# Experts' second products laid out by tokens and weighed on VectorE, and the order of four sequences written out as a string

### What is the reference?

```python
combined = jnp.concatenate([nx, evidence, anchor], axis=-1)
router_probs = jax.nn.softmax(combined @ router_W + router_b, axis=-1)
h = jax.nn.silu(jnp.einsum('btc,ecr->bter', combined, e_w1) + e_b1)
expert_out = jnp.einsum('bter,erh->bteh', h, e_w2) + e_b2
routed = jnp.sum(expert_out * router_probs[..., None], axis=-2)
g = jax.nn.sigmoid(jax.nn.silu(combined @ gate_w1 + gate_b1) @ gate_w2 + gate_b2)
refined_delta = g * (routed @ out_w + out_b)
return x + refined_delta
```

### Which lines change?

In the mixture layer, the second products of each expert are made with the hidden values as the stationary operand, 128 tokens at a time, so that each expert's output leaves as tokens by features, in a PSUM bank of its own. VectorE multiplies it by the probability of its token, a scalar per partition, and adds it to a sum in SBUF. GpSimd starts that sum with the biases weighed by the probabilities (`expert_bias`). The transposes of the probabilities, their spreading over the partitions, the weighing of the hidden values and the bias product are gone. The gate is transposed in place of the gated result, and VectorE does the gating in the last step. The order of all steps is no longer picked greedily: each letter of the string `MERGE` names the stream whose next step follows (a to d the four chains, e the tables, the others the attention streams of each sequence). The table of durations, which still serves the choice of banks and the filler products of the setup, has new numbers.

```diff
-    experts = of(s, ("router",), ("router_exp",), ("gate_h",), ("router_probs",), ("expert_h", 0), ("probs_t",), ("expert_h", 1), ("weigh", 0),
-                 ("expert_h", 2), ("expert_h", 3), ("weigh", 1), ("route", 0), ("expert_h", 4), ("expert_h", 5), ("weigh", 2), ("route", 1),
-                 ("gate",), ("route", 2), ("routed",))
+    experts = of(s, ("router",), ("router_exp",), ("gate_h",), ("router_probs",), ("expert_bias",), ("expert_h", 0), ("expert_h", 1), ("expert_h", 2),
+                 ("route", 0), ("expert_h", 3), ("expert_h", 4), ("route", 1), ("expert_h", 5), ("gate",), ("route", 2))
...
+MERGE = ("acacaeaecaaacaaaecaabaaaeeeaaacacceaeacecbbcceeceacaebcegcgggcgaaggbeggfccgfafaggaaahcahggahgahgifgccghhgigghigcffghgfcg"
...
+         "ccccdadcdcccddcddddddcbdbdd")
...
-            best = None
-            left = [sum(map(len, stream.values())) for stream in streams]
...
-                    key = at[0] - EAGER[name] - URGE[lane][phase[lane] if name == "chain" else CORE_PHASE[items[0][2]] if name != "tables" else 0] - min(FAIR * max(0, left[lane] - min(left)), CAP)
...
+        streams = [deque(items) for items in chains + [tables()]] + [deque() for _ in range(4 * LANES)]
+        for letter in MERGE:
+            n = ord(letter) - ord("a")
+            self.marks(streams, n, True)
+            item = streams[n].popleft()
             self.run(item)
-            if item[1] in CLOSING:
-                phase[item[0] % LANES] = min(phase[item[0] % LANES] + 1, 7)
             if item[1] == "pv" and item[2] in SELF and item[3:] == (HG - 1, TB - 1):
                 del self.taken["values"]
             if item[1] == "exp" and item[2] in SELF and item[4] == pairs(item[2]) - 1:
...
-        gt, ro = ([u[s][:, i, :] for s in range(B)] for i in range(2))
+        gt, sum_t = ([u[s][:, i, :] for s in range(B)] for i in range(2))
...
+                def expert_bias(k, s):
+
+                    pool.wait_ge(dve_done, count("dve", (s, "router_probs")))
+                    pool.wait_ge(act_done, count("act", (s, "l1_probs_t")))
+                    tmp = blocks(sum_t[s][:, :])
+                    for e in range(E):
+                        by_token = prob[s][:, :, e:e + 1].to_broadcast([P, TB, D])
+                        ins = pool.tensor_tensor(tmp if e else xn[s][:, :, :], e2b[:, e:e + 1, :].to_broadcast([P, TB, D]), by_token, ALU.mult)
+                        link(pool, pool_link, n, ins)
+                        if e:
+                            ins = pool.tensor_tensor(xn[s][:, :, :], xn[s][:, :, :], tmp, ALU.add)
+                            if e < E - 1:
+                                link(pool, pool_link, n, ins)
+                    ins.then_inc(pool_done, 1)
...
-                def probs_t(k, s):
-                    act.wait_ge(pe_done, count("pe", k))
-                    act.activation(prob_t[s][:, :], bank(k)[0:E, :], ACT.Identity).then_inc(act_done, 1)
...
-                        dve.tensor_copy(e2b[:, :], bank(k)[0:E, 0:D]).then_inc(dve_done, 1)
+                        dve.tensor_copy(e2b[:, :, :], blocks(bank(k)[:, 0:E * D], E)).then_inc(dve_done, 1)
...
-                def weigh(k, s, e):
+                def route(k, s, e):
 
                     dve.wait_ge(pe_done, count("pe", k))
-                    dve.wait_ge(act_done, count("act", (s, "expert_h", 2 * e + 1)))
-                    for c in range(2):
-                        h = hid[s][:, 2 * e + c, :]
-                        ins = dve.tensor_tensor(h, h, bank(k)[:, :], ALU.mult)
+                    if e == 0:
+                        dve.wait_ge(pool_done, count("pool", (s, "expert_bias")))
+                    else:
+                        dve.wait_ge(dve_done, count("dve", (s, "route", e - 1)))
+                    b = blocks(bank(k)[:, :])
+                    for t in range(TB):
+                        ins = dve.scalar_tensor_tensor(xn[s][:, t, :], b[:, t, :], prob[s][:, t, e:e + 1], xn[s][:, t, :], ALU.mult, ALU.add)
                     ins.then_inc(dve_done, 1)
 
-                def routed(k, s):
-                    dve.wait_ge(pe_done, count("pe", (s, "route", E - 1)))
-                    dve.wait_ge(act_done, count("act", (s, "gate")))
-                    dve.scalar_tensor_tensor(ro[s][:, :], gt[s][:, :], 1.0, bank((s, "route", 0))[:, :], ALU.add, ALU.mult).then_inc(dve_done, 1)
-
                 def l1_add(k, s):
 
                     dve.wait_ge(pe_done, count("pe", k))
-                    dve.scalar_tensor_tensor(x[s][:, :, :], blocks(bank(k)[:, :]), 0.5, x[s][:, :, :], ALU.mult, ALU.add).then_inc(dve_done, 1)
+                    dve.wait_ge(dve_done, count("dve", (s, "route", E - 1)))
+                    do(dve.scalar_tensor_tensor(blocks(sum_t[s][:, :]), blocks(bank(k)[:, :]), 1.0, xn[s][:, :, :], ALU.add, ALU.mult))
+                    dve.scalar_tensor_tensor(x[s][:, :, :], blocks(sum_t[s][:, :]), 0.5, x[s][:, :, :], ALU.mult, ALU.add).then_inc(dve_done, 1)
...
-                        pe.matmul(b[0:E, 0:D], e_b2[:, :], w_out[:, :], start=True, stop=False)
-                        ins = pe.matmul(b[0:E, 0:D], ones[0:1, 0:E], rows[0:1, R_OUT, :], start=False, stop=True)
+                        for e in range(E):
+                            pe.matmul(b[:, e * D:(e + 1) * D], bvb[:, 3 + e, :], w_out[:, :], start=True, stop=False)
+                            ins = pe.matmul(b[:, e * D:(e + 1) * D], ones[0:1, :], rows[0:1, R_OUT, :], start=False, stop=True)
...
-                def probs_t(k, s):
-                    b = free_bank(pe, k)
-                    pe.wait_ge(dve_done, count("dve", (s, "router_probs")))
-                    for t in range(TB):
-                        ins = pe.transpose(b[0:E, t * P:(t + 1) * P], prob[s][:, t, :], ident[:, :])
-                    ins.then_inc(pe_done, 1)
-
-                def weigh(k, s, e):
-
-                    b = free_bank(pe, k)
-                    pe.wait_ge(act_done, count("act", (s, "probs_t")))
-                    pe.matmul(b[:, :], pick[:, e, :], prob_t[s][:, :], start=True, stop=True).then_inc(pe_done, 1)
-
                 def gate(k, s):
                     b = free_bank(pe, k)
                     pe.wait_ge(act_done, count("act", (s, "gate_h")))
                     pe.matmul(b[:, :], w_g2[:, :], gh[s][:, :], start=True, stop=True).then_inc(pe_done, 1)
 
                 def route(k, s, e):
-                    b = free_bank(pe, k) if e == 0 else bank((s, "route", 0))
-                    if e == 0:
-                        pe.matmul(b[:, :], e2b[:, :], prob_t[s][:, :], start=True, stop=False)
-                    pe.wait_ge(dve_done, count("dve", (s, "weigh", e)))
-                    for i in (2 * e, 2 * e + 1):
-                        ins = pe.matmul(b[:, :], w_e2o[:, i, :], hid[s][:, i, :], start=False, stop=(i == 2 * E - 1))
+                    b = free_bank(pe, k)
+                    pe.wait_ge(act_done, count("act", (s, "expert_h", 2 * e + 1)))
+                    for t in range(TB):
+                        for c in range(2):
+                            ins = pe.matmul(b[:, t * D:(t + 1) * D], hid[s][:, 2 * e + c, t * P:(t + 1) * P], w_e2o[:, 2 * e + c, :],
+                                            start=(c == 0), stop=(c == 1))
                     ins.then_inc(pe_done, 1)
 
                 def l1_add(k, s):
                     b = free_bank(pe, k)
-                    pe.wait_ge(dve_done, count("dve", (s, "routed")))
+                    pe.wait_ge(act_done, count("act", (s, "gate")))
                     for t in range(TB):
-                        ins = pe.transpose(b[:, t * P:(t + 1) * P], ro[s][:, t * P:(t + 1) * P], ident[:, :])
+                        ins = pe.transpose(b[:, t * P:(t + 1) * P], gt[s][:, t * P:(t + 1) * P], ident[:, :])
```

More of the change, by code:

```diff
@@ L19 @@
+from collections import deque
 from contextlib import ExitStack
@@ L225 @@
+TILE = {("max", 0): (.226, 1.28), ("max", 3): (.226, 1.135), ("exp", 0): (.46, .922)}
+TILE_HOLDS = {"max": (.154, .71), "exp": (.235, .91)}
+LANDED = {"load": 2.5, "store": 2.2, "part1_out": 2.4, "parts_out": (2.2, 2.6), "stack": (4.1, 2.7), "ctx_out": 2.7, "mask_swap": 2.5, "ctx_stack": 2.5, "max_rows": 1.95}
+MOVES = {"load": .3, "store": .9, "part1_out": 1.2, "parts_out": (1.2, 2.4), "stack": (1.4, .7), "ctx_out": 1.2, "mask_swap": .7, "ctx_stack": .8, "max_rows": .1}
 LOADED = {"w_ada": 0., "w_mod": 3., "trig": 4., "mask": 6., "setup": 9., "late": 13.}
-LINK = {"pe": .35, "act": .22, "dve": .2, "pool": .15, "sp": 0.}
+LINK = {"pe": .215, "act": .2, "dve": .18, "pool": .11, "sp": .05}
@@ L229 @@
 NEVER = 1e9
-ROW_MODES = {"pv": 1, "max": 2, "exp": 2, "weigh": 4}
-SWITCH = .1
-WARM, WARM_FIRST = .22, 24
[L233 to L236, removed]
[3 rows of a table removed]
[L240 to L243, removed]
@@ L244 @@
-SAME = 0.00436
-CLOSING, CORE_PHASE = ("attn_out", "mlp_add", "l1_add"), {0: 0, 1: 1, 2: 4, 3: 5, 4: 6}
-FAIR, CAP = 0.0017697, 52.10127
```

(89 more changed lines are left out.)

40 lines of the change are left out of this document (18 added, 22 removed), and 3 rows, old and new, of the table URGE.

### What does the profiler show before the change?

One profiled execution on the slowest core, in us unless ns is written; L12 is line 12 of the kernel. 1 busy time (PEld: TensorE's weight loads), 2 busy tenths in 40 slices (PEclk: granted clock), 3 DMA queues, 4 the chain that ended last, 5 costly groups with the idle time before them and its releaser, 6 DMA issues.

```text
span 920.6 us, 16312 instructions
## 1 busy us (share of the span) xinstructions
PE 819.0 (89%) x5802; PEld 336.4 (37%) x5802; DVE 639.9 (70%) x1661; ACT 507.6 (55%) x671; POOL 178.7 (19%) x444
## 2 busy tenths in 40 slices
PE   7878989997888998899999998998878999999788
PEld 7653323323223234444444434322332232323333
DVE  5868988996868855543453545689888888786532
ACT  0113655654546676673537363267566776876663
POOL 0312012012110222200030323122224021112300
PEclk7977999998989999999999898899999999999989
DMA  9153112212331302000020217014325041212301
GB/s 326 67 138 70 40 49 84 54 53 70 73 88 36 73 3 73 3 7 0 1 70 8 69 42 172 3 41 113 69 59 134 28 100 32 70 42 60 72 3 35
DMA packets 69603, 58.22 MB, mean 63 GB/s; under 512 B 23479, under 2 KB 66563, under 8 KB 69252
## 3 DMA queue, kind: packets, MB, share of 16 engines
q1 hardware_dynamic: 68200, 55.27, 23.5%
q10 hardware_dynamic: 1324, 1.92, 0.6%
HBM read 31.17 MB, written 24.49 MB: 60 GB/s over the span
## 4 chain that ended last, share of the span: by engine, by line
PE 60%; DVE 20%; ACT 7%; issue 5%; DMA 3%; SPq 1%; POOL 1%; ACTq 0%; DVEq 0%; POOLq 0%
PE pv_bank L1619 13%; DVE bank L1334 7%; PE bank L1562 5%; ACT pr L1085 5%; PE bank L1712 3%; PE bank L1678 3%; DVE mx L1337 3%; PE bank L1725 3%; PE bank L1599 3%; PE bank L1679 3%; PE bank L1730 3%; PE bank L1589 3%; PE bank L1531 2%; DVE mx L1339 2%; PE bank L1644 2%
## 5 line engine op out<-in xcount | busy, mean ns | idle before, releaser
L1085 ACT ACTIVATE pr<-bank 128x1024 f32<-128x1024 f32 (+1 forms) x352 | 340.6, 1023 | 119.6 <-PE bank L1594 78.3
L1334 DVE CUSTOM_DVE_ANT_0 bank<-bank,mask_q 128x512 f32<-128x512 f32 x256 | 169.1, 720 | 29.5 <-PE bank L1562 29.2
L1337 DVE TENSOR_REDUCE mx<-bank 128x2 f32<-128x1024 f32 x128 | 153.0, 1221 | 34.0 <-PE bank L1562 32.7
L1619 PE MATMUL pv_bank<-pr,va 128*32 128x512 f32 x1024 | 137.4, 614 | 0.0
L1562 PE MATMUL bank<-ks,qs 49*128 49x512 bf16 x512 | 96.3, 401 | 25.5 <-issue 8.0
L1339 DVE TENSOR_REDUCE mx<-bank 128x8 f32<-128x616 f32 x96 | 72.9, 793 | 28.0 <-PE bank L1568 27.7
L983 POOL CAST mp<-mx 128x16 bf16<-128x16 f32 x80 | 15.9, 199 | 351.1 <-DVE mx L1334 162.0
L1562 PEld LDWEIGHTS bank<-ks,qs 49*128 49x128 bf16 x512 | 23.6, 94 | 123.7 <-issue 49.3
L1589 PE MATMUL bank<-qs,ks 52*64 52x512 bf16 x512 | 55.2, 421 | 13.8 <-DMA qs<-mrow 8.2
L972 POOL TENSOR_TENSOR rstd<-var,eps_pow 128x4 f32<-128x4 f32 x32 | 32.4, 1014 | 170.1 <-DVE var L1281 169.8
L1362 DVE TENSOR_TENSOR x<-x,bank 128x512 f32<-128x512 f32 x28 | 19.3, 688 | 55.0 <-PE bank L1644 30.8
(11 more groups left out here) (224 smaller groups left out, 1272.7 us busy)
## 6 DMA issues: line engine op xcount, KB each, us to landing
qs<-q_parts SPq DMA_DIRECT2D x80, 192.0 KB, 4.3
q_parts<-xn SPq DMA_DIRECT2D x20, 384.0 KB, 2.6
ks<-k_parts SPq DMA_DIRECT2D x64, 96.0 KB, 2.7
q_parts<-xn SPq DMA_DIRECT2D x20, 256.0 KB, 2.2
k_parts<-u SPq DMA_DIRECT2D x8, 384.0 KB, 2.6
q_parts<-u SPq DMA_DIRECT2D x20, 128.0 KB, 2.1
qs<-mrow SPq DMA_DIRECT2D x160, 6.0 KB
late<-late_w SPq DMA_DIRECT2D x1, 2432.0 KB, 18.2
```

What stands on the lines that cost most here:

```text
L1085: act.activation(pr[0:K, at:at + 2, :], pair(k)[0:K, :, :], ACT.Exp, scale=SCALE).then_inc(act_done, 1)
L1334: ins = dve.tensor_tensor_reduce(b[:, e, :], b[:, e, :], mask_q[:, qb, :], 1.0, -3e38, ALU.add, ALU.max, dst[:, e, g, qb:qb + 1])
L1337: dve.tensor_reduce(dst[:, :, g, qb], b[:, :, :], AX.X, ALU.max).then_inc(dve_done, 1)
L1619: ins = pe.matmul(b[32 * j:32 * j + 32, :], w, pr[:, n + j, :], start=(hg % 2 == 0 and kb == 0), stop=(hg % 2 == 1 and kb == last), skip_g ...
```

### How long did it take before?

| what | value |
|---|---|
| median of 3 runs | 919.29 us (917.26 to 920.08) |
| profiled execution, its own time | 922.78 us |
| span of its profile | 920.6 us |
| mean granted TensorE clock | 0.942 of full speed |
| TensorE products busy | 819.0 us (89%), 5802 instructions |
| VectorE busy | 639.9 us (70%) |
| ScalarE busy | 507.6 us (55%) |
| GpSimd busy | 178.7 us (19%) |
| chain that ended last | TensorE 60%, VectorE 20%, ScalarE 7%, issue 5%, transfers 3% |

### What did the forecast say?

The prediction took TensorE to bound the kernel, most of all in the experts' work. From 919.3 us it took 21 for TensorE's saved work, added 3 given back and took 6 for idle time: 895 us, range 872 to 911.

### Faster or slower?

Change in run time: -10.7%.

| kernel | median | lowest to highest | runs | ratio to before (95% interval) |
|---|---|---|---|---|
| before | 919.68 us | 917.26 to 924.17 | 4 | |
| after | 821.81 us | 819.37 to 824.26 | 4 | 0.893 (0.889 to 0.898) |

The profiled execution of after took 820.57 us. Parts of its page: the span, busy us of TensorE, VectorE and GpSimd, the granted TensorE clock in 40 slices (tenths), and the chain that ended last.

A forecast was written before the change was run, and what follows sets the result against it.

The forecast's parts named there:

- TensorE bounds the stretch, so its removed work comes off almost one for one, 21 us.: Experts' work, about 400 to 615 us: TensorE is nearly always busy, so about 21 us less work shortens the kernel equally.
- GpSimd and the longer chain give back 2 to 4 us.: Mixture layer: GpSimd's bias passes, some 6 us per sequence, and a norm waiting for two more VectorE passes cost 2 to 4 us.
- VectorE comes out about even.: Mixture layer: VectorE loses weighing (15.4 us) and gating (2.7), gains 48 operations (about 14.6) and a second pass (2.8).
- The new order is worth 6 us, with a wide margin.: Whole kernel: the string replacing the greedy merge changes TensorE's 101.6 us of idle time, put at -6 us.
- The strongest way to a slower end: Whole kernel: the fixed order fits real durations worse, 35 us more idle, about 934 us; chance of slower 0.08.

### Why the prediction had the side right and the size wrong

The prediction was 895 us, within 872 to 911; measured were 821.81 us against 919.68.

**The main cause.** The order of the steps made the gain. With the new arithmetic and the old table of durations in both kernels, the old order took 916.66 us (ratio to before 0.998) and the new order 831.81 us (0.907): 85 of the 98 us. The new table, which chooses PSUM banks and filler products, took off another 10 us, to 821.81 us (0.893). The new arithmetic in the old order gave nothing: 916.66 us against 916.64. With the old arithmetic, the new order and table gave 61 us (855.96 us), so 34 us need both parts.

**"TensorE bounds the stretch, so its removed work comes off almost one for one, 21 us."** This step failed for the order that it was read from: it gave nothing there. The work did go: TensorE's busy time fell from 819.0 to 795.8 us with the arithmetic alone, and the products cost about what was foreseen (21.7 us gone; the second products 26.9 us in the old order and 24.1 us in the new, against a forecast of 27 to 29). But TensorE's idle time between 400 and 600 us rose from 9.2 to 25.0 us. So TensorE's 95% busy share there was no proof that the next work was ready; GpSimd's new step, below, is one thing that it waited for, and the rest is not traced wait by wait.

**"GpSimd and the longer chain give back 2 to 4 us."** The mechanism was right and the size too small. GpSimd's bias step costs 5.7 us per sequence, as forecast (some 6). With four of its five operations left out, the kernel with the new arithmetic in the old order went from 916.66 to 905.2 us, so 11.5 us had gone there. The prediction looked for the delay at the short steps between maxima and exponentials; the largest that the trace shows is at a norm. Its factor stood in GpSimd's queue behind another sequence's bias step, and VectorE stood idle 9.69 us for it (3.75 us in the kernel before, 4.74 us with the short bias step). In the kernel after, VectorE's idle time for norms' factors is 6.6 us in all against 11.9 before, so there the order keeps them clear; one weighted sum waits 5.0 us for the bias step itself.

**"VectorE comes out about even."** Right: its new steps take 19.0 us, the old ones took 20.9.

**"The new order is worth 6 us, with a wide margin."** This is the term that made the miss. It measured 85 us. The prediction named the right quantity, 101.6 us of TensorE idle time, but gave it 6 us where it fell by 47.0, to 54.6 us. It put nothing down for what else an order moves, which is TensorE's busy time: that fell by 54.8 us against the 21 of the sum. The fillers of the setup are 12.6 us of it. Another part is the clock. At half clock, TensorE's work takes twice as long: in the kernel before, the mask products of the scores start 0.43 us apart from 215.10 us at full clock, and 0.85 us apart from 223.01 us at half. After the first 95 us, TensorE ran at half clock for 70 us before and 8 us after, and was busy for 66 and 7 of them; an estimate from these numbers is that half of the difference, some 30 us, was lost before and is not lost after. (The setup takes some 7 us of it back, with 51 us at half clock against 38 in its first 95 us.) Of the 70 us, 20 stand behind products of 3 rows; in the 8 us ahead of each of the other stretches TensorE has gaps of 0.3 to 3.3 us. Nor did the prediction read VectorE's 61.9 us of waits for self-attention scores, which were there in the profile before, as time that an order could win; they fell to 16.2 us. Between 100 and 400 us, where the arithmetic is the same, TensorE was busy 266.6 us before and 290.0 us after.

The gain comes from the whole length of the kernel: with only the first 690 of 1827 steps in the new order the kernel took 886.08 us, 31 us less than with none in it, and the norm ahead of sequence 1's first MLP came at 340 us in place of 371. What in the order makes it is only partly settled. Moving 152 maxima steps of the new order later, each next to another, cost 61 us and brought VectorE's waits for scores back to 55.8 us, so the places of these steps can undo most of what the order won. (The edit moves many steps at once, and TensorE's and ScalarE's waits grew with VectorE's.) But moving 50 such steps apart in the old order made it 13 us slower. The rule is not "never two maxima in a row"; that a maximum must stand where its banks and its operands are ready is an argument and not shown. No single rule that turns the old order into the new was found.

**What the prediction left out: the clock.** The new arithmetic is worth nothing in the old order but 34 us in the new (855.96 us with the old arithmetic, 821.81 with the new). Of these, some 12 us are the price of few rows, most of it TensorE's clock. With the old arithmetic in the new order, widening the products of 3 rows to 128 rows, 125 of them zeros, took the kernel from 855.96 to 844.12 us, and in the two traces the half-clock time after 400 us from 30.6 to 6.8 us. Over all four executions of each, the time lost to the clock fell by 9 us; the widened products are 1.4 us cheaper in themselves. In the kernel before, TensorE had been busy 5.99 of 6 us, two such products among its work, when the clock fell. The other 22 us are about what the sum had for the removed work (21 us), which suggests, but does not show, that the term was fit for an order that can use the time. In the old order, taking the products of 3 rows away did not raise the clock on average (0.944 over ten executions of the new arithmetic, 0.946 over thirteen of before); TensorE's longer gaps there may have cost what the rows gave back, which is not shown.

The Trainium skill, "TensorE: Matmul & The Clock Gate", Part 1, What's actually happening, says that the clock is set by how busy TensorE has been recently. The trace agrees where TensorE stood idle, as for 3.28 us ahead of 222.58 us in the kernel before, with half clock from 222.5 us; it does not agree at 523 us, where a busy TensorE lost its clock to products of few rows, and there the measurement decides. The same page, Why this matters for your kernels, says "K=32 single mm = same time as K=128". The page speaks of 32 rows; the traces show that 3 rows save nothing either: 640 ns with 3 rows, 592 ns with 128.

**The strongest way to a slower end**, a fixed order that fits the chip's real durations worse, did not come about. That it was a real danger the runs show: moving 152 steps cost 61 us. (Its own terms, 919.3 - 21 + 3 + 35, give 936 us and not 934.)

### What carries over to other kernels?

Where every engine works off a fixed order, measure a change of arithmetic in the order that will carry it: the arithmetic that is worth 34 us in the new order was worth nothing in the old one. Read the waits of the second engine as well as the idle time of the first, since gaps on TensorE can cost twice, once idle and once at half clock. Ahead of moving work to a lightly used engine, look at what stands behind it in that engine's queue.

### What did the runs show of the hardware that was not expected?

- Products of 3 rows bring TensorE's clock down although it is busy nearly without a gap: 0.52 of full clock in the 7 us after two of them, with 5.99 of 6 us busy ahead. The same products over 128 rows, most of them zeros in the constant, kept it up (30.6 to 6.8 us at half clock in one trace of each, mean clock 0.955 to 0.964 over four executions of each). The transposes that leave 3 rows stayed in both kernels, so they are not what made the difference.
- Products of few columns stand ahead of such a fall too. In the kernel after, 16 router products of 3 columns each start between 367.9 and 369.8 us, TensorE has no gap of 0.3 us or more in the 8 us ahead, and the clock is at half from 370.7 us; in the kernel with the widened products the like stands ahead of 509.0 us. Each kernel has four such groups and the clock falls behind one of them, and no run takes these products away, so that they are the cause is not shown.
- The filler products of the setup fell from 15.2 to 2.6 us of TensorE time. The mean clock of the first 100 us fell from 0.81 to 0.74, and the first cross-attention's norm of sequence 0 still came at 186 in place of 238 us. What the fillers alone are worth was not run.
